# Attention times values on 32-column tiles of TensorE instead of 64-column tiles

## The diff under test

The product of one window and one `j` is split in two: instead of one with 64 queries as stationary columns, two with 32 each. The four products of a pair of windows go to the four quarters of the PSUM partitions. The moving operand is the same, and is streamed twice as often. The score products (`score_cols`) already use tiles of 32 rows and 64 columns, eight in the array, and are as they were.

```diff
                 for t in range(2 * h, min(2 * h + 2, GROUP_PAIRS[gg])):
                     for j in range(QUADS):
-                        for w2 in range(2):
-                            c = (t % 2) * QUADS * VCOLS + j * VCOLS
-                            m = mm(bank[6 + h][64 * w2:64 * w2 + 64, c:c + VCOLS],
-                                   prob[:, j, 2 * t + w2, :], vx[:, gg, 2 * t + w2, j, :], start=True, stop=True)
+                        for q in range(4):
+                            c, w = (t % 2) * QUADS * VCOLS + j * VCOLS, 2 * t + q // 2
+                            m = mm(bank[6 + h][32 * q:32 * q + 32, c:c + VCOLS],
+                                   prob[:, j, w, 32 * (q % 2):32 * (q % 2) + 32], vx[:, gg, w, j, :],
+                                   start=True, stop=True)
                 m.then_inc(pv_mm, 1)
```

## The program it belongs to

```python
q, k, v = jnp.split(qkv, 3, axis=-1)
q, k, v = (to_heads(q), to_heads(k), to_heads(v))   # (784 windows, 8 heads, 64 tokens, 16)
scores = jnp.einsum('nhqd,nhkd->nhqk', q * scale, k)
attn = jax.nn.softmax(scores, axis=-1)
o = jnp.einsum('nhqk,nhkd->nhqd', attn, v)
o = o.transpose(0, 2, 1, 3).reshape(-1, T, C)
o = o @ w_out.T + b_out
```

## The kernel as it stood

| what | value |
|---|---|
| median time | 2759.55 us |
| profiled execution, its own time | 2760.2 us |
| its span | 2758.4 us |
| TensorE matmul busy | 2589.6 us (94%) |
| TensorE weight load busy | 2131.3 us (77%) |
| VectorE busy | 2266.0 us (82%) |
| ScalarE busy | 2134.6 us (77%) |
| 600 to 1000 us: TensorE, VectorE, ScalarE busy | 370.40, 343.32, 291.10 of 400 us |
| granted TensorE clock, 600 to 1000 us | 1.00 of 2.4 GHz |
| share of the chain that ended last: TensorE, of it `attend` | 85%, 7% |

### Profiler output for the unedited kernel

How to read it: one execution, slowest core, us unless ns; L and a number is a source line. 1 busy time by engine, 2 the same in 40 slices (tenths; PEclk the granted TensorE clock), 3 DMA queues, 4 the chain that set the end, 5 groups by cost and what they waited for, 6 DMA issues and landing times.

```text
span 2758.4 us, 89023 instructions
## 1 busy us (share of the span) xinstructions
PE 2589.6 (94%) x34410; PEld 2131.3 (77%) x34410; DVE 2266.0 (82%) x5003; ACT 2134.6 (77%) x3921; POOL 1368.3 (50%) x1322
## 2 busy tenths in 40 slices
PE   2999899989999999899979999999999999999999
PEld 2777677767777777799958888888888888888887
DVE  5888788888887888577788888888888888888885
ACT  2777677767777777455569999999999999999997
POOL 1555455545555555345524555555555555555454
PEclk9999999999999999899989999999999999999999
DMA  4222122222221111233301101111111011100000
GB/s 138 75 69 72 55 88 80 67 64 81 72 73 43 53 53 41 88 100 114 113 14 41 40 30 41 41 41 37 40 41 38 34 40 40 41 24 20 20 20 21
DMA packets 55773, 151.83 MB, mean 55 GB/s; under 512 B 6609, under 2 KB 20945, under 8 KB 55633
## 3 DMA queue, kind: packets, MB, share of 16 engines
q1 hardware_dynamic: 55632, 149.93, 16.9%
HBM read 98.52 MB, written 51.38 MB: 54 GB/s over the span
## 4 chain that ended last, share of the span: by engine, by line
PE 85%; DVE 6%; ACT 5%; issue 3%; DMA 1%; POOL 1%; DVEq 0%; SPq 0%; POOLq 0%; ACTq 0%
PE bank L1255 14%; PE bank L1257 14%; PE bank L1256 14%; PE bank L1487 12%; PE bank L1320 7%; PE bank L1309 5%; PE bank L1408 5%; ACT prob L663 4%; PE bank L1416 3%; PE bank L1334 3%; DVE vx L933 3%; PE bank L1272 2%; PE bank L1244 2%; PE bank L1304 1%; DMA ximg<-x_in 1%
## 5 line engine op out<-in xcount | busy, mean ns | idle before, releaser
L598 POOL TENSOR_TENSOR hl<-hf,hh 128x448 fp32r<-128x448 f32 x448 | 517.7, 1156 | 637.8 <-ACT hh L791 637.8
L1139 DVE SCALAR_TENSOR_TENSOR bank<-oring,dw,bank 128x448 f32<-128x448 f32 x896 | 614.9, 686 | 20.1
L1487 PE MATMUL bank<-hw,w 128*128 128x448 f32 x896 | 391.2, 538 | 0.0
L1255 PE MATMUL bank<-t1h,w_hi 128*128 128x448 f32 x896 | 365.0, 407 | 6.0 <-DVE t1l L1156 6.0
L788 ACT ACTIVATE hf<-bank,fc1b 128x448 f32<-128x448 f32 x448 | 282.6, 631 | 111.7 <-PE bank L1257 111.7
L1257 PE MATMUL bank<-t1l,w_hi 128*128 128x448 f32 x896 | 325.7, 364 | 0.0
L1256 PE MATMUL bank<-t1h,w_lo 128*128 128x448 f32 x896 | 323.1, 361 | 0.0
L1320 PEld LDWEIGHTS bank<-vx,prob 128*64 128x64 f32 x6272 | 202.9, 139 | 100.9 <-issue 83.3
L791 ACT ACTIVATE hh<-hf 128x448 fp32r<-128x448 f32 x448 | 259.2, 579 | 14.2
L782 ACT ACTIVATE hw<-bank,fc1b 128x448 f32<-128x448 f32 x448 | 265.9, 618 | 0.4 <-PE bank L1257 0.4
L940 DVE TENSOR_REDUCE mx<-bank 128x8 bf16<-128x512 f32 x448 | 248.4, 617 | 10.2 <-PE bank L1289 7.4
(11 more groups left out here) (156 smaller groups left out, 6810.8 us busy)
## 6 DMA issues: line engine op xcount, KB each, us to landing
ximg<-x SPq DMA_DIRECT2D x112, 448.0 KB, 3.4
ximg<-x_in SPq DMA_DIRECT2D x56, 448.0 KB, 3.4
x<-ximg SPq DMA_DIRECT2D x56, 448.0 KB, 2.5
y_out<-yb SPq DMA_DIRECT2D x112, 224.0 KB, 1.9
xs<-x_in SPq DMA_DIRECT2D x42, 448.0 KB, 3.4
wm<-wm_in SPq DMA_DIRECT2D x1, 512.0 KB, 4.1
w1f<-w_in SPq DMA_DIRECT2D x1, 512.0 KB, 5.3
w<-w_in SPq DMA_DIRECT2D x1, 512.0 KB, 7.4
```

What stands on the lines that cost most here:

```text
L598: g.tensor_tensor(hl[:, k, :], hf[:, k % 2, :], hh[:, k, :].bitcast(F32), ALU.subtract).then_inc(hl_ready, 1)
L1139: m = d.scalar_tensor_tensor(acc, src, dw[:, k:k + 1], acc, ALU.mult, ALU.add)
L1255: mm(out, w[0], x[0], start=start, stop=False)
L1487: m = mm(out, w2[:, j, :], hw[:, WHOLE_J.index(j), :], start=first, stop=last)
```

## A guess before measuring

The prediction took TensorE as busy nearly all of the window attention, about the first 1,100 us. Of 19 to 38 us saved there it counted 20 us, leading to 2740 us, range 2715 to 2795 us.

## Measured

Change in run time: -0.44%.

The changed kernel takes 2748.87 us (median of five, 2745.68 to 2752.13) against 2760.31 us before in the same session: 0.9956 of the time before, 95% interval 0.9942 to 0.9971. It is 11.4 us faster, or 0.44%. The profiled execution took 2752.13 us, with a span of 2750.3 us.

The account below looks back on a forecast made before the run.

Parts of the forecast that it names:

- Shorter attention by four tiles in turn: Window attention, probabilities times values: a record costs 11.5 to 13 ns, two replace 29 ns, saving 19 to 38 us in all.
- tiles side by side: Probabilities-values products on TensorE: column tiles overlap; 29 ns a record is two tiles in turn, each loaded and streamed in 59 ns.
- Not all of it reaches the end: Query projection after attention needs VectorE's outputs: some 0.16 us free, larger gain becomes a wait unless VectorE moves forward; 20 us counted.
- The way to the other side: Window attention: column tiles don't overlap in streaming, 6,272 added records of 29 ns add 182 us, 2941 us; chance of slower 0.27.

## Afterwards

### Why the prediction was right in direction and mechanism, and wrong in two sizes

**The cause of the outcome.** The product of probabilities and values got faster by about 70 us of TensorE's time, and the kernel by 11.4 us (2760.31 to 2748.87 us, 0.9956, interval 0.9942 to 0.9971). Per two steps, 1.26 us less attention met 1.14 us more waiting ahead of the query projection. That projection needs the bank in which the first half of the attention lies until VectorE has divided it, and VectorE, which works in order, comes to the division behind the maxima and, in three images of four, behind 1.15 us of statistics for the next image. With only those statistics moved into another wait of VectorE the changed kernel took 2727.21 us. With the keys projected and taken out before the queries, so that TensorE had work while it waited, it took 2730.38 us; the same reordering of the kernel before changed nothing (2761.77 against 2761.49 us).

**Shorter attention by four tiles in turn: right, and too small.** The forecast put a record at 11.5 to 13 ns in place of 29 ns for an old one, two for one, and 19 to 38 us in all. Between a half of 32 records (0.39 us) and one of 64 (0.70 us) a record costs 9.7 ns, and a half for two pairs of windows fell from 1.06 to about 0.7 us. 1.26 us in two steps, 56 times, is 70 us. The term that was mis-sized is the turn, the time from one record on a tile to the next on the same tile. The forecast took 59 ns for two tiles of 64 columns and, with half a load taken off, 46 to 53 ns for four of 32; no run shows the 46 to 53 ns. Four records took 39 ns instead. With four products in a row on one tile, its records started about 30 ns apart, where those on a tile of 64 columns start 58 ns apart: half the columns took off nearly half the turn of a tile. How that parts into load and streaming was not measured.

**The reason for it, tiles side by side: shown.** With the same products in another order, four in a row on one 32-column tile, a half took 1.49 us and the kernel 2837.93 us. In that order the split would thus have lost 75 us on the kernel before (2762.9 us in that session); taking the tiles in turn is what wins. The Trainium skill states, in TensorEngine Tiling (Array Packing), section Key Properties, that different tiles can load and multiply in parallel. The two orders agree with it: a product of two records costs 22 ns in turn (0.70 us by 32) and 47 ns in runs on one tile.

**Not all of it reaches the end: right, and the place was right.** The forecast named the query projection and VectorE's division, with 0.16 us to spare in one step, and counted 20 us of gain. The wait for that division rose from 0.3 to 10.7 us between 600 and 1000 us. What it did not see is how little would be left: whether VectorE would move forward with the shorter step it left open. In the last image it does, and two steps fall from 18.61 to 17.80 us. In the first three, VectorE runs from the value copies through statistics and maxima to the division without a gap, and two steps fall by only 0.1 us. The gain came out at 11.4 us in place of 20 us for that reason; about 10 us more of stops without a visible cause, where the code runs once for each image, also took from it, by an amount that was not measured.

That 11.4 us lies near 20 us is in part luck. The saving was 70 us, about two to four times what was forecast, and a sixth of it reached the end, where the forecast counted on half of it or more; the 20 us came from no sum of its own.

**The way to the other side** (a new record as dear as an old one, 2941 us) didn't come. The price in the trace is a third of that.

### What to carry to other kernels

When the stationary operand has few columns, split it over all the column tiles of TensorE and issue the products so that neighbours use different tiles: here the same products cost 22 ns each in turn and 47 ns in runs. Before counting on a saving on the busiest engine, look at what it does next and when the buffer for that comes free: here the hand-over had 0.16 us to spare in one step, and two steps became only 0.1 us shorter in three images of four, until work with another buffer was put into the gap or the other engine did that piece earlier. When an order is exchanged on one engine, exchange it on the engine that consumes it in order too; on TensorE alone it cost the kernel before 0.6%.

### What the runs showed of the hardware that was not expected

Products on four column tiles, all over the same 128 rows, start 9.7 ns apart by the record, where records on one such tile start about 30 ns apart: the tiles of the same rows load and multiply over each other. Four tiles at 30 ns each would give 7.5 ns; what holds them at 9.7 ns was not found. The Trainium skill says in TensorE: Matmul & The Clock Gate, section The mechanism, that a weight load overlaps matmuls under way only when the row group differs; the same section has loads run ahead into a background weight buffer as well. Here the row group is the same and only the column tile differs, and the pace shows the overlap; the measurement decides.

The stationary columns count in the price of a record, besides the turn of the tiles: a tile of 32 columns took a record about every 30 ns, a tile of 64 columns every 58 ns, with the same 34 moving columns and 128 rows. The price of a further record is 9.7 ns with four tiles of 32 columns in turn, 20 ns with four products in a row on each of them (a half of 32 records took 0.85 us, one of 64 took 1.49 us), and 29 ns with two tiles of 64 columns in turn. How much of that is load and how much streaming was not measured.
